# VectorE adds x in the node pass in place of identity products on TensorE, and GpSimd makes the low feature parts of groups 0 to 5

## What was changed

In `s3_pe` the wait for x and the identity products go, and the wait for `leaky` moves ahead of the bias product. In `s3_dve` VectorE adds the bank to x in SBUF, in place, and the statistics are read from that sum; `x1_act` goes. The low parts of groups 0 to 5 of the first layer are made by GpSimd (`first_pool`): for groups 0 to 2 behind the gathers of groups 4 to 6, for groups 3 to 5 behind all gathers. The low part of group 6 stays on VectorE.

```diff
     def mlp_pool(pool, between=None, low=None):
         for g in range(G):
             ...  
                 pool.indirect_dma_start(out=agg[:, g % 3, t - 4 * g, :], ...).then_inc(agg_in[g % 3], 16)
+            if low and g >= 4:
+                low(pool, g - 4)
+        for g in range(G - 4, G - 1) if low else ():
+            low(pool, g)

     def s3_pe(pe, g):
+        pe.wait_ge(leaky, g + 1)
         if g >= 2:
             pe.wait_ge(x1_ready, g - 1)
         k, m = len(tiles(g)), max(n for _, n in tiles(g))
         nc.tensor.matmul(oP[g % 2][0:m, 0:k * P].rearrange("p (j f) -> p j f", f=P), w["ones3"][:, 0:m],
                          w["b2parts"][:, None, :].broadcast_to([3, k, P]), start=True, stop=False)
-        pe.wait_ge(xr_in[g % 3], total(g, 3))
-        for t, n in tiles(g):
-            j = t - 4 * g
-            nc.tensor.matmul(oP[g % 2][0:n, j * P:(j + 1) * P], w["ident"][0:n, 0:n], xr[0:n, g % 3, j, :],
-                             start=False, stop=False)
-        pe.wait_ge(leaky, g + 1)

     def s3_dve(dve, g):
         dve.wait_ge(o_ready, g + 1)
+        dve.wait_ge(xr_in[g % 3], total(g, 3))
+        if k:
+            nc_last = nc.vector.tensor_tensor(xr[:, g % 3, 0:k, :], oP[g % 2][:, 0:k * P].rearrange("p (j f) -> p j f", f=P),
+                                              xr[:, g % 3, 0:k, :], ALU.add)
+        if k < len(ts):
+            n = ts[-1][1]
+            nc_last = nc.vector.tensor_tensor(xr[0:n, g % 3, k, :], oP[g % 2][0:n, k * P:(k + 1) * P],
+                                              xr[0:n, g % 3, k, :], ALU.add)
+        nc_last.then_inc(x1_ready, 1)
+        dve.wait_ge(x1_ready, g + 1)
         ...
-            ins = nc.vector.bn_stats(stats[0:n, j, :], oP[g % 2][0:n, j * P:(j + 1) * P])
+            ins = nc.vector.bn_stats(stats[0:n, j, :], xr[0:n, g % 3, j, :])

-    def x1_act(act, g):
-        act.wait_ge(ln, 5 * g + 1)
-        ...
-            ins = nc.scalar.copy(xr[:, g % 3, 0:k, :], oP[g % 2][:, 0:k * P].rearrange("p (j f) -> p j f", f=P))
-        ...
-        ins.then_inc(x1_ready, 1)

     def first_dve(dve, turn):
         ...
             if g >= 2:
                 dve.wait_ge(m_top, g - 1)
+                dve.wait_ge(m_low, g - 1)
             nc.vector.tensor_scalar(cut.bitcast(I32), rows.bitcast(I32), TOP_BITS, None, ALU.bitwise_and
                                     ).then_inc(m_cut, 1)
-            dve.wait_ge(m_cut, g + 1)
-            low = part(g, 1) if g < G - 1 else parts[TWIN:TWIN + last, T - 1, 0:1, :]
-            nc.vector.tensor_tensor(low, rows, cut, ALU.subtract).then_inc(m_low, 1)
+            if g == G - 1:
+                dve.wait_ge(m_cut, g + 1)
+                dve.wait_ge(m_low, g)
+                nc.vector.tensor_tensor(parts[TWIN:TWIN + last, T - 1, 0:1, :], rows, cut, ALU.subtract).then_inc(m_low, 1)

+    def first_pool(pool, g):
+        k = len(tiles(g))
+        pool.wait_ge(m_cut, g + 1)
+        nc.gpsimd.tensor_tensor(part(g, 1), h2[:, g % 3, 0:k, :], high[:, g % 2, 0:k, :], ALU.subtract).then_inc(m_low, 1)
```

More of the change, by code:

```diff
@@ L35 @@
 Folds = namedtuple("Folds", "turned_pe turned_act folded_pe folded_act done")
-Start = namedtuple("Start", "pe_ahead pe dve act_ahead dve_ahead act")
+Start = namedtuple("Start", "pe_ahead pe dve act_ahead dve_ahead act pool")
 class Plan:
@@ L145, in _ @@
             first.pool(pool)
-            second.pool(pool, first.seam_pool)
+            second.pool(pool, first.seam_pool, start.pool)
             third.pool(pool)
@@ L1267, in mlp_sp, with mlp_pool @@
         sp.wait_ge(fold_out, 16)
-    def mlp_pool(pool, between=None):
+    def mlp_pool(pool, between=None, low=None):
         if between:
@@ L1365, in s3_dve @@
         dve.wait_ge(o_ready, g + 1)
+        dve.wait_ge(xr_in[g % 3], total(g, 3))
         ts = tiles(g)
+        k = len([1 for _, n in ts if n == P])
+        if k:
+            nc_last = nc.vector.tensor_tensor(xr[:, g % 3, 0:k, :], oP[g % 2][:, 0:k * P].rearrange("p (j f) -> p j f", f=P),
+                                              xr[:, g % 3, 0:k, :], ALU.add)
+            rows_ = P
+        if k < len(ts):
[4 more added lines that the diff above has]
+        dve.wait_ge(x1_ready, g + 1)
         if g >= 2:
@@ L1390, in s3_dve_late @@
                                        op0=ALU.mult, op1=ALU.mult).then_inc(ln, 1)
-    def x1_act(act, g):
-        act.wait_ge(ln, 5 * g + 1)
-        ts = tiles(g)
-        k = len([1 for _, n in ts if n == P])
-        if k:
-            ins = nc.scalar.copy(xr[:, g % 3, 0:k, :], oP[g % 2][:, 0:k * P].rearrange("p (j f) -> p j f", f=P))
-        if k < len(ts):
-            n = ts[-1][1]
-            ins = nc.scalar.copy(xr[0:n, g % 3, k, :], oP[g % 2][0:n, k * P:(k + 1) * P])
-        ins.then_inc(x1_ready, 1)
     def root_act(act, g):
@@ L1410, in s3_act @@
         act.wait_ge(ln, 5 * g + 5)
-        act.wait_ge(x1_ready, g + 1)
         if g == 0:
@@ L1507, in mlp_act @@
                 s2_act(act, turn)
-            if turn - 1 in range(G):
-                x1_act(act, turn - 1)
             if start:
@@ L2208, in layers_dve @@
             layers_other(dve, widen_dve, None, gate_dve, m_groups_dve, output_dve)
-    start = Start(pe_ahead, first_pe, first_dve, act_ahead, dve_ahead, first_act)
+    start = Start(pe_ahead, first_pe, first_dve, act_ahead, dve_ahead, first_act, first_pool)
     return Stage([layers_sp] if one_by_one else [twins_sp, layers_sp], output_pool, layers_act,
```

## What the kernel has to compute

```python
h = jnp.maximum(_layernorm(x), 0.0)
# first layer
messages = h[src] * edge_weight[:, None]
agg = maximum over the edges of each dst (0 where a node has none)
u = (1.0 + eps) * h + agg
v = u @ w1.T + b1
v = jnp.where(v >= 0, v, 0.01 * v)
x = x + (v @ w2.T + b2)                  # x1: the addition that the change moves
h = jnp.maximum(_layernorm(x), 0.0)      # h2: the features of the four GRU layers
node_embed = h
for l in range(4):
    m = h @ weight[l]
    agg = segment_sum(m[src], dst)
    h = gru_cell(agg, h, ...)
return x + h + node_embed
```

## The kernel as it stood

| | before |
|---|---|
| median of 3 runs | 1037.04 us (1035.6 to 1040.61) |
| the profiled execution, time / span | 1037.78 us / 1036.1 us |
| TensorE busy | 756.4 us (73%) |
| VectorE busy | 705.4 us (68%) |
| ScalarE busy | 665.2 us (64%) |
| GpSimd busy | 430.2 us (42%) |
| node pass in the span | about 551 to 600 us |

### Profiler output for the unedited kernel

How to read it: one execution, slowest core, us unless ns; L and a number is a source line. 1 busy time by engine, 2 the same in 40 slices (tenths; PEclk the granted TensorE clock), 3 DMA queues, 4 the chain that set the end, 5 groups by cost and what they waited for, 6 DMA issues and landing times. The chain is left out here.

```text
span 1036.1 us, 14019 instructions
## 1 busy us (share of the span) xinstructions
PE 756.4 (73%) x3781; PEld 526.8 (51%) x3781; DVE 705.4 (68%) x1957; ACT 665.2 (64%) x1504; POOL 430.2 (42%) x448
## 2 busy tenths in 40 slices
PE   1254466556565656575657999999999999999992
PEld 1011134324343434343314777778776878688761
DVE  8899888879978987699897743365345444554423
ACT  5887666677657764867774885557565666566530
POOL 2777777777777777677777200000000000000002
PEclk9999877866876787679756999999999999999996
DMA  6653333333333333233334500000000000000024
GB/s 186 165 165 100 102 105 102 102 105 106 109 104 103 115 102 102 84 103 115 102 122 139 150 20 1 1 9 1 1 1 3 5 0 0 0 9 0 1 68 120
DMA packets 61743, 75.82 MB, mean 73 GB/s; under 512 B 11266, under 2 KB 39701, under 8 KB 61672
## 3 DMA queue, kind: packets, MB, share of 16 engines
q1 hardware_dynamic: 47944, 46.87, 14.2%
q0 software_dynamic: 13728, 28.14, 10.8%
HBM read 40.22 MB, written 34.58 MB: 72 GB/s over the span
## 5 line engine op out<-in xcount | busy, mean ns | idle before, releaser
L490 POOL DMA_INDIRECT rows<-h_rows,idx x400 | 388.0, 970 | 144.7 <-issue 106.9
L705 PE MATMUL bank<-hot_cnt,hot_src 128*128 128x500 bf16 x416 | 170.8, 506 | 223.3 <-DVE hot_cnt L1009 148.5
L1877 PE MATMUL bank<-wide,parts 128*128 128x448 f32 x1372 | 294.8, 373 | 0.9 <-ACT parts L1827 0.5
L1877 PEld LDWEIGHTS bank<-wide,parts 128*128 128x128 f32 x1372 | 256.6, 188 | 31.8 <-issue 7.4
L1851 ACT CAST wide<-counts 128x1344 fp32r<-128x1344 uint8 x140 | 182.4, 1314 | 50.3 <-PE bank L1877 45.5
L2184 POOL TENSOR_TENSOR counts<-counts 128x512 f32<-128x512 f32 x5 | 6.9, 1401 | 440.4 <-DMA counts<-x_rows 440.4
L705 PEld LDWEIGHTS bank<-hot_cnt,hot_src 128*128 128x128 bf16 x416 | 31.4, 106 | 310.7 <-issue 218.4
L1022 DVE SCALAR_TENSOR_TENSOR xs_run<-xs_run,now,rows 128x128 f32<-128x128 f32 x415 | 141.2, 340 | 53.7 <-ACT rows L620 52.2
L1032 DVE TENSOR_TENSOR counts<-bank,counts 128x500 f32 x208 | 140.3, 674 | 18.0 <-PE bank L705 13.4
L1009 DVE TENSOR_SCALAR hot_cnt<-iota_count,now 128x500 bf16<-128x500 f16 x416 | 147.4, 375 | 0.0
L598 ACT ACTIVATE hot_src<-iota_src,src_now 128x128 bf16<-128x128 bf16 x416 | 132.1, 388 | 23.5 <-PE bank L705 22.6
(11 more groups left out here) (211 smaller groups left out, 766.7 us busy)
## 6 DMA issues: line engine op xcount, KB each, us to landing
run_rows<-xs_run SPq DMA_DIRECT2D x104, 256.0 KB, 2.1
rows<-h_rows,idx POOLq DMA_INDIRECT x400
xs_run<-in_x_dram SPq DMA_DIRECT2D x6, 256.0 KB, 4.3
h_rows<-xs_run SPq DMA_DIRECT2D x6, 256.0 KB
shared<-h_rows SPq DMA_DIRECT2D x6, 256.0 KB, 4.8
xr<-in_x_dram SPq DMA_DIRECT2D x6, 256.0 KB, 4.1
xT<-h_rows SPq DMA_DIRECT2D x6, 256.0 KB
x_rows<-xr SPq DMA_DIRECT2D x6, 256.0 KB, 3.5
```

The lines of the kernel that those rows point to most:

```text
L490: pool.indirect_dma_start(out=rows[:, b, j, :], out_offset=None, in_=h1_dram, in_offset=bass.IndirectOffsetOnAxis(ap=idx[:, b, j:j + 1], a ...
L705: mm = nc.tensor.matmul(countP[v][:, 0:TW], hot_src[:, u % 2, 2 * v + j, :], hot_cnt[:, 2 * v + j, :], start=(j == 0), stop=(j == 1))
L1877: mm = nc.tensor.matmul(aP[c % 2][:, 0:W], parts[:, t, k, :], wide[:, slot_of(c, j), t % FIVE, :], start=(t == 0 and k == 0), stop=(t == T ...
```

## Timing with the edit

The kernel now needs 0.51% more time.

| | before | after |
|---|---|---|
| median (11 runs each) | 1038.2 us (1035.22 to 1040.61) | 1043.14 us (1039.32 to 1046.48) |
| ratio to before, 95% interval | | 1.0051 (1.0035 to 1.0067) |
| the profiled execution, time / span | 1037.78 / 1036.1 us | 1042.5 / 1040.8 us |

The change made the kernel 0.51% slower, about 5 us.

A forecast was written before the change was run, and what follows sets the result against it. Two rings of nearly equal length, ScalarE's and TensorE's, were taken to bound a node-pass turn of about 6.6 us. Minus 0.5, plus 1.4, plus 0.6 in the tail made about 1.5 us slower: 1038.5 us, range 1034 to 1043.

The forecast's parts named there:

- The eight identity products are off the ring: Node pass, TensorE: they run while VectorE makes the leaky values, so removing them was put at no gain in the turn.
- the later clock: TensorE, with less to do, gets its full clock later: near 1043 us; slower by over 0.5% had chance 0.14.
- ScalarE's copy, 0.58 us a turn, is worth at most the 0.30 us of TensorE's slack: Node pass: dropping the copy gains about 0.2 us in each of two or three turns, minus 0.5 us in the sum.
- the last turns lose 0.6 us: End of the node pass, TensorE alone the limit: later turns lose 0.1 to 0.2 us each, 0.6 in the tail.
- the later statistics fall mostly into slack: Node pass, VectorE: the statistics come 0.7 us later, which was taken to go mostly into slack.
- The low parts of groups 0 and 1 come late and hold TensorE up by 1.4 us: GpSimd's subtractions stand behind gathers there, holding TensorE up about 1 us once and 0.4 us for group 0.
- this blocking: GpSimd's subtraction and VectorE's passes slow one another: near 1043 us; slower by over 0.5% had chance 0.14.
- The bias product in series: TensorE's part of each turn: 0.39 us now behind the leaky wait, some 0.25 us of it given back.

## Afterwards

### Why the prediction missed

The change was forecast to cost 1.5 us: 1038.5 us, a range from 1034 to 1043 us, and a chance of 0.80 that the time stays within 0.5%. It costs about 5 us (1043.14 us against 1038.2 us, ratio 1.0051), just outside the range. The direction was right; the size and the main cause were not.

Below, a turn is the time from one of ScalarE's passes over the w1 product to the next, turn 0 is the first, and every ratio is to runs of the kernel before timed beside that kernel.

**The main cause is TensorE's clock.** The identity products were work that TensorE did while it waited for VectorE's leaky values. Without them it stands still for 1.51 us there at the start of the node pass, and its clock stays at 1.2 GHz longer: until 562.5 us and again from 566.0 to 572.8 us in the kernel after, where before it was at 2.4 GHz from 559.6 us on. The transposes then take 1.06 us in place of 0.60 us, the eight w2 products 2.07 us in place of 1.45 us, and the first two turns take 2.45 us more. Three kernels show it. With the low parts back on VectorE, so that GpSimd's subtractions had no part in it, the kernel after still took 1041.68 us (ratio 1.0051, 1.0032 to 1.0070). With that and unused products put into TensorE's wait, it took 1038.36 us (ratio 1.0002, 0.9988 to 1.0015). The kernel before with nothing but the identity products removed took 1042.15 us (ratio 1.0032, 1.0018 to 1.0046), though work was only taken out. The traces, one of each kernel, fall in two sets. In the four kernels with products in the wait the clock first rose 7.8 to 8.5 us behind VectorE's first pass over the maxima; in the four without them it rose 10.4, 10.7, 18.0 and 25.4 us behind it. The Trainium skill, TensorE: Matmul & The Clock Gate, section "What's actually happening", says that "the default state is throttled, and activity releases the throttle". These runs agree with that: with the unused products the clock rose 8.4 us behind that first pass, without them 18.0 us.

**"The eight identity products are off the ring", so they cost nothing and are worth nothing: the step that failed.** It was right that at the full clock they cost nothing: in a trace of the kernel before without them the turns 1 to 5 took 5.60, 6.60, 6.61, 6.04 and 4.89 us, against 5.60, 6.60, 6.61, 6.06 and 4.90 us with them. But it put their removal at nothing in the sum too, and named the later clock only as a rival near 1043 us. That rival is what happened: their removal alone cost 0.32%, and the addition on VectorE with all that goes with it, low parts left where they were, 0.51%. The trace before already had the warning: the granted clock was 0.50 until 559.6 us and 1.00 after it, and the identity products (2.08 us from 556.98 us) stood in the unbroken run of TensorE's work just ahead of the rise.

**ScalarE's copy, 0.58 us a turn, is worth at most the 0.30 us of TensorE's slack, 0.5 us in all, and the last turns lose 0.6 us: right in kind.** With the clock kept by unused products and the low parts on VectorE, the turn 3 to 4 went from 6.61 to 6.32 us, but others gave it back (turn 2 to 3 from 6.60 to 6.94 us, turn 5 to 6 from 4.90 to 5.35 us). The first four turns together were 0.15 us shorter than before in place of 0.5 us, the last three 0.35 us longer in place of 0.6 us: 0.2 us more in all, where 0.1 us was forecast. That the later statistics fall mostly into slack was too hopeful: the addition puts 0.69 us ahead of them, in turn 2 of that kernel the leaky pass started 1.64 us after ScalarE's pass in place of 0.72 us, and in the kernel after ScalarE waits 1.85 us for the statistics ahead of turn 6.

**The low parts of groups 0 and 1 come late and hold TensorE up by 1.4 us: wrong mechanism, and the size near by luck.** They were not late. In the kernel after the low part of group 1 is ready at 579.20 us and its products start at 581.69 us. With the low parts on GpSimd as the only change the low parts of groups 0 and 1 were ready at 570.37 and 576.81 us, and their products started at 571.40 and 579.23 us. What GpSimd costs is VectorE's time: the 128x4 shift rose from 163 to 1141 ns in the mean, and with the low parts on GpSimd as the only change two passes of 0.75 and 0.69 us took 2.04 and 2.49 us. That kernel took 1039.51 us, 2.05 us more than the 1037.46 us of the kernel before beside it, or 2.7 us by the ratio (1.0026), where 1.4 us was forecast for another reason. The prediction had named this blocking only as a way to 1043 us. The Trainium skill, SBUF — State Buffer, section "Who interferes with whom", says that a VectorE instruction with two inputs in SBUF contends with a GpSimd instruction that reads SBUF. All three passes have two such inputs, and the trace agrees; by that rule alone even a pass over 4 columns is exposed, and here the shift over 4 columns went from 0.16 to 1.25 us.

**The two halves of the change together cost no more than one of them, as far as the ratios tell.** The addition on VectorE with the low parts left there gives 1.0051, the low parts on GpSimd alone 1.0026, both together 1.0051. The intervals, each about 0.0015 to 0.002 to either side, are too wide to say that the two don't add up. Where GpSimd's subtraction falls decides what it costs. In the kernel after all five blocked passes are the short shift. In three of these turns the leaky pass behind it started 0.81 to 0.83 us after ScalarE's pass in place of 0.72 us, so the block cost 0.1 us; in the other two it started 1.76 us after it in place of 0.72 us, and 1.51 us in place of 0.61 us. With the clock restored by unused products but the low parts still on GpSimd, the first two turns were short (5.79 and 5.45 us), but a blocked pass of 2.04 us made the next turn 9.04 us, and the kernel took 1040.79 us (ratio 1.0040). How much one cost hides of the other is open.

**The bias product in series** was counted at 0.1 to 0.2 us a turn. Put ahead of the wait again, in the kernel after, it made the last three turns up to 0.4 us shorter, and the kernel took 1042.21 us (ratio 1.0046), not to be told from 1.0051. It is no main cause.

Left open: how the 5 us divide between the clock and GpSimd's blocks, and when the clock rises in the executions that were not traced. The seven turns of the two traces differ by 3.4 us and the spans by 4.7 us, and single executions of one kernel differ by more than the remainder. The slower executions of the kernel before without its identity products (ten of twelve, 1040.15 to 1046.23 us) have no trace.

### What to carry to other kernels

Before taking work off TensorE that only fills a wait, look at the granted clock around it: if it has just risen, or is about to, the filling work may be what holds it up, and its removal is paid for by all the products behind it. Before giving GpSimd an elementwise pass over SBUF, list VectorE's instructions with two SBUF inputs that can run beside it; each, however short, may be stretched by about the whole GpSimd instruction or, as the pass of 0.69 us that took 2.49 us, by more. Test the halves of a change alone and together: here either half alone cost time, and putting only the low parts back on VectorE gave nothing back that the ratio shows.

### What the runs showed of the hardware

- Work added to TensorE whose sums are thrown away took a kernel from 1.0051 to 1.0002 of the time before, and the removal of work from the kernel before cost 0.32%. The granted clock first rose 7.8 to 8.5 us behind VectorE's first pass over the maxima in the four kernels that had this work, and 10.4 to 25.4 us in the four that had not (one trace each).
- The clock fell back once in two of the kernels: from 566.0 to 572.8 us in the kernel after, where TensorE had stood still for 1.51 us until 565.43 us, and from 572.7 to 576.2 us with unused products and the low parts on GpSimd, where it had stood still for 1.23 us until 572.28 us. Eight products that took 1.87 us at the full clock took 3.25 us there.
- A 128x4 VectorE instruction of 0.16 us took 1.25 us when GpSimd's subtraction (1.27 us, 128x512) started within 0.05 us of it, and 1.69 us when VectorE's record began 0.37 us ahead of GpSimd's. Passes of 0.75 and 0.69 us, whose records began 0.21 and 0.66 us ahead of GpSimd's, took 2.04 and 2.49 us, and both ended 0.56 us behind it. Which of the two instructions really began first the records don't settle.
- GpSimd's gathers, which run beside the same VectorE passes in the kernel before, did not stretch them (means of 0.75, 0.69 and 0.16 us).
